# Weaving a half expert tile's up products into the down products of the tile before it

**Profiler page.** The page is one execution under the profiler, slowest core; times in us unless marked ns, Lnnn a source line. Parts: engine busy times, 40 slices in busy tenths (PEclk is TensorE's granted clock), DMA queues, the critical chain, the costliest instruction groups (busy, mean ns, idle before and its releaser), DMA issues.

```text
span 656.7 us, 18913 instructions
## 1 busy us (share of the span) xinstructions
PE 621.0 (95%) x5366; PEld 513.3 (78%) x5367; DVE 456.7 (70%) x1290; ACT 309.4 (47%) x562; POOL 288.3 (44%) x301
## 2 busy tenths in 40 slices
PE   1799999999999999999997989999999999999994
PEld 1589999999999999999985767777777777677772
DVE  4757676676766767768788777676776677776671
ACT  3757676676766744333342333233333343343331
POOL 3665665556556532131133434434434344434333
PEclk9999999999999999999998999999999999999998
DMA  8579797887887856466236544435434345344342
GB/s 283 178 259 323 283 311 266 278 292 246 309 277 269 295 163 238 154 204 184 70 79 162 103 70 66 64 57 79 67 55 74 54 73 77 60 67 81 51 55 32
DMA packets 84206, 103.55 MB, mean 158 GB/s; under 512 B 46093, under 2 KB 76363, under 8 KB 80843
## 3 DMA queue, kind: packets, MB, share of 16 engines
q1 hardware_dynamic: 71962, 85.78, 42.9%
q0 software_dynamic: 12064, 17.18, 14.6%
q10 hardware_dynamic: 144, 0.13, 0.1%
HBM read 74.36 MB, written 22.71 MB: 148 GB/s over the span
## 4 chain that ended last, share of the span: by engine, by line
PE 88%; DVE 4%; issue 2%; ACT 2%; DMA 2%; POOL 0%; DVEq 0%; SPq 0%; POOLq 0%; ACTq 0%
PE acc L1098 33%; PE tp L1203 22%; PE acc L1218 14%; PE tp L1083 11%; PE acc L1220 7%; DMA w2s<-in_x_dram 1%; DVE wst L837 1%; PE small L1110 1%; DVE hid L1005 1%; ACT w2s L476 1%; DMA out_dram<-adj_in,zi 1%; PE small L1120 1%; DVE adj_in L998 0%; ACT hid L482 0%; POOL out_dram L697 0%
## 5 line engine op out<-in xcount | busy, mean ns | idle before, releaser
L1098 PE MATMUL acc<-hid,adjT 128*128 128x256 f16 x2028 | 249.6, 274 | 0.0
L1098 PEld LDWEIGHTS acc<-hid,adjT 128*128 128x128 f16 x2028 | 196.0, 98 | 22.3
L1203 PE MATMUL tp<-adj_in,w1s 128*128 128x256 f16 (+1 forms) x1488 | 162.8, 266 | 2.5 <-issue 2.4
L1203 PEld LDWEIGHTS tp<-adj_in,w1s 128*128 x1488 | 138.8, 98 | 25.7 <-issue 4.7
L1218 PE MATMUL acc<-w2s,hid 128*128 x456 | 149.9, 379 | 2.5 <-issue 2.5
L697 POOL DMA_INDIRECT out_dram<-adj_in,zi x62 | 98.0, 1580 | 99.1 <-ACT adj_in L561 83.2
L872 DVE SCALAR_TENSOR_TENSOR adjT<-tp,adjT 128x640 f16<-128x640 f32 (+1 forms) x156 | 114.3, 734 | 36.7 <-ACT adjT L497 33.0
L497 ACT ACTIVATE adjT<-tp 128x640 f16<-128x640 f32 (+1 forms) x156 | 98.3, 631 | 72.8 <-PE tp L1083 71.9
L1220 PE MATMUL acc<-w2s,hid 128*128 x456 | 124.3, 273 | 0.0
L1083 PE MATMUL tp<-ident,adj_in 128*128 128x128 f32 x676 | 101.5, 277 | 18.7 <-DMA adj_in<-in_adj_dram 11.4
L547 ACT ACTIVATE hid<-adj_in 128x512 f16<-128x512 f32 x124 | 76.1, 628 | 82.4 <-DVE adj_in L998 82.1
(11 more groups left out here) (143 smaller groups left out, 422.1 us busy)
## 6 DMA issues: line engine op xcount, KB each, us to landing
adj_in<-in_adj_dram SPq DMA_DIRECT2D x24, 1663.5 KB, 8.9
wst<-in_L_ffn_W_dram SPq DMA_DIRECT2D x32, 512.0 KB, 4.3
adj_in<-in_L_ffn_b_dram SPq DMA_DIRECT2D x31, 128.0 KB, 3.5
out_dram<-xin SPq DMA_DIRECT2D x26, 128.0 KB, 3.2
xin<-in_x_dram SPq DMA_DIRECT2D x25, 128.0 KB, 2.0
x_rows<-x_rows SPq DMA_DIRECT2D x8, 260.0 KB
x_rows<-w1s POOLq DMA_DIRECT2D x7, 260.0 KB, 5.6
adj_in<-in_adj_dram SPq DMA_DIRECT2D x1, 1455.6 KB, 8.4
```

The lines of the kernel that those rows point to most:

```text
L1098: last = nc.tensor.matmul(acc[s][:, 0, :], adjT[:, g % NBUF, av, b * P:(b + 1) * P], hid[:, blk, hv, :], start=(blk == 0 and n == 0), stop ...
L1203: last = nc.tensor.matmul(h_ps[c // 2][:, c % 2, slots], w, xT[:, s, xv, k, slots], start=(k == 0 and n == 0), stop=(k == KD - 1 and n == 2))
```

**Starting point.**

- median of three runs: 659.47 us (658.91 to 661.73)
- the profiled execution's own time: 658.47 us
- its span in the trace: 656.7 us
- PE (TensorE matmul) busy: 621.0 us, 95%
- PEld (weight loads) busy: 513.3 us, 78%
- DVE (VectorE) busy: 456.7 us, 70%
- ACT (ScalarE) busy: 309.4 us, 47%
- POOL (GpSimd) busy: 288.3 us, 44%
- L1203, up products: x1488, 162.8 us
- L1218 and L1220, down products: x456 each, 149.9 and 124.3 us

**Task.**

```python
x = x + adj @ (layernorm(x) * gnn_W)                    # x: 3327 x 256, adj: 3327 x 3327
n = layernorm(x)
scores = n @ Wg + bg                                    # 8 experts
top, idx = top_k(scores, 2); weights = softmax(top)
h = relu(n @ W1[e] + b1[e])                             # 256 -> 1024, for each chosen expert e
y = h @ W2[e] + b2[e]                                   # 1024 -> 256
x = x + sum over the two experts of weights * y
```

**Modification.** In the early tiles only the last (t = 3), and in the loop without conditions every tile, now goes through `next_and_this`. It loads the code of tile t + 1. Where that is a whole tile, the order is as before, but the down products stand inside the same branch. Where it is a half tile, `woven` runs: after each three up products of tile t + 1 (one chunk, one k) comes one pair of down products of tile t, 16 pairs after 16 triples (for a half tile t, 8 pairs, after the triples with k = 0). The bodies of the two products are moved to `up_chunk` and `down_chunk` without other changes. The loop with tests is as before.

```diff
+            sure.all = True
+            if_used.all = False
             for t in range(EARLY):
                 body(t, t % 2, t // 2, sure)
...
+                def up_chunk(t, s, e, c, k, slots):
+
+                    for n, (wv, xv) in enumerate(((0, 0), (0, 1), (1, 0))):
+                        w = w1s[:, bass.ds(e, 1), wv, k, c * P:(c + 1) * P].rearrange("p a n -> p (a n)")
+                        last = nc.tensor.matmul(h_ps[c // 2][:, c % 2, slots], w, xT[:, s, xv, k, slots],
+                                                start=(k == 0 and n == 0), stop=(k == KD - 1 and n == 2))
+                    if c % 2 and k == KD - 1:
+                        last.then_inc(h_done, 1)
+
                 def up_halves(t, s, q, e, halves):
 
-                    slots = slice(0, halves * P)
                     pe.wait_ge(xT_ld[s], 16 * (q + 1))
                     for c in range(KH):
                         if c % 2 == 0:
                             need(pe, h32_rdy, KB * (t - 1) + c // 2 + 1)
                         for k in range(KD):
...
+                            up_chunk(t, s, e, c, k, slice(0, halves * P))
+
+                def down_chunk(t, s, e, halves, h, c):
+
+                    if h == 0 and c % 2 == 0:
+                        pe.wait_ge(h_lo, KB * t + c // 2 + 1)
+                    w = w2s[:, bass.ds(e, 1), c, :, :].rearrange("p a v d -> p (a v) d")
+                    if c == 0:
+                        need(pe, yb_rdy, NH * (t - 1) + h + 1)
+                    at = slice(h * P, (h + 1) * P)
+                    nc.tensor.matmul(acc[h][:, :, :], hsp[:, s, 0, c, at], w, start=(c == 0), stop=False,
+                                     skip_group_check=True)
+                    last = nc.tensor.matmul(acc[h][:, 1, :], hsp[:, s, 1, c, at], w[:, 0, :], start=False,
+                                            stop=(c == KH - 1), skip_group_check=True)
+                    if c == KH - 1:
+                        last.then_inc(y_done, NH // halves)
 
                 def down_halves(t, s, e, halves):
 
                     for h in range(halves):
                         for c in range(KH):
...
+                            down_chunk(t, s, e, halves, h, c)
+
+                def woven(u, q, e_up, t, s, e, halves):
+
+                    pe.wait_ge(xT_ld[1 - s], 16 * (q + s + 1))
+                    down_of = iter([(h, c) for h in range(halves) for c in range(KH)])
+                    for c in range(KH):
+                        if c % 2 == 0:
+                            need(pe, h32_rdy, KB * (u - 1) + c // 2 + 1)
+                        for k in range(KD):
+                            up_chunk(u, 1 - s, e_up, c, k, slice(0, P))
+                            if k < halves:
+                                down_chunk(t, s, e, halves, *next(down_of))
+
+                def next_and_this(u, t, s, q, v):
+
+                    w = load_code(u)
+                    with pe.If(w < E):
+                        up_halves(u, 1 - s, q + s, w.with_bounds(min_val=0, max_val=E - 1), NH)
+                        down(t, s, v)
+                    with pe.Else():
+                        in_halves(t, v, lambda e, halves: woven(
+                            u, q, (w - E).with_bounds(min_val=0, max_val=E - 1), t, s, e, halves))
 
                 def tile(t, s, q, have):
                     v = load_code(t)
+                    if have.all and (not isinstance(t, int) or t == EARLY - 1):
+                        next_and_this(t + 1, t, s, q, v)
+                        return
                     with have(t + 1) as u:
                         up(u, 1 - s, q + s, load_code(u))
```

**Forecast.** The prediction took TensorE to bound the kernel where the change acts. Weaving would gain 1.2 us a site, 4.9 us for four, with nothing charged for VectorE's delay, giving 654.5 us, range 651.5 to 659.0.

**Effect.** New time over old: 1.0083, so slower.

| | before | after |
|---|---|---|
| median | 659.85 us (657.37 to 661.73, 20 runs) | 665.44 us (660.84 to 668.9, 20 runs) |
| profiled span | 656.7 us | 663.0 us |
| granted TensorE clock over the span | 0.993 | 0.985 |
| packets of instruction queue q8, whole span | 20 | 22 |

The ratio is 1.0083, 95% interval 1.0067 to 1.0098: slower by 0.8%. The range of the prediction ended at 659.0 us.

What follows compares the result with a forecast made beforehand.

Steps and rivals of the forecast that it cites:

- What bounds the stage: Expert stage, 444 to 600 us: TensorE bounds, with 0.7 us idle put down to issue, so gain needs tighter packing.
- Why half ups are slow: Half tiles' up products: 94 ns each because the instruction queue falls behind on register operations; long down products would hide it.
- an estimate of 56: Half-width up products: with half the columns, each should stream in half of 113 ns, about 56 ns.
- The rival that nothing would be packed: Woven sites: a weight load may start only one product ahead, so weaving packs nothing; slower by over 0.5% had 0.09.
- The size of the gain: Four woven half-tile sites: two thirds of 1.8 us taken, 1.2 us a site, 4.9 us for four.
- This back-pressure: After each woven site: later hidden-layer results delay VectorE by about 5 us, with slack within two tiles; charged nothing.
- The strongest counter-case: Loop tiles: weaving packs nothing and longer jumps add 0.2 us to each of 20: 663.5 us; over 0.5% slower had 0.09.

**Why the prediction was wrong: the gain came, and the skipped code cost more.**

The prediction was 654.5 us, within 651.5 to 659.0; it came to 665.44 us.

**What bounds the stage: right, but for the first pass.** The prediction took TensorE as the bound. Its idle time in 444 to 600 us stayed near 1 us in both traces. When the loop is first entered, though, TensorE stood still for want of code (below).

**Why half ups are slow, and what weaving gives: right in kind.** It said that half-width up products lose time because TensorE's instruction stream, with its register operations, falls behind, and that long down products would hide this. Alone the half ups took 94 ns each, woven 55 ns each, against an estimate of 56. The rival that nothing would be packed is refuted. That the register operations are the reason is argued and not shown: no run takes them out, and the half ups in the written-out tiles, with 26 of them seen and not 31, took 72 ns each. As to a page's figure: the Trainium skill's page "TensorE: Matmul & The Clock Gate", section "Back-to-back issue gap", gives about 81 ns for each pair of a weight load and a matmul of 128 columns in a sustained stream. The trace has 94 ns for half ups with their register operations, and 55 ns for the same products in triples between long ones, so neither case here is at the page's figure.

**The size of the gain: 4.9 us said, 2.7 us found.** Three sites gave 1.06, 0.99 and 0.93 us with the tile behind each. Of the 1.46 us that the first of them won, about 0.4 us was given back behind it: the up products after the half tile's down products waited 0.2 to 0.4 us for VectorE, which gets the last of the half tile's hidden layer only when the woven site ends. This back-pressure was seen and charged at nothing. The fourth site, the one in the written-out tiles, cost 0.25 us: its half ups had taken only 3.47 us before, not 4.51, so 0.80 us was won (8.68 to 7.88 us), but the next up products started 1.05 us later than they could have, with a wait of 0.89 us for VectorE before them. One site was taken for four.

**The cost of the longer code: the step that failed.** The sum had no term for code that doesn't run. The gain mis-sized by 2.2 us would alone have left the time inside the range; this term, 8.3 us, took it out. The strongest counter-case did name a larger loop body with longer jumps, at 0.2 us for each of 20 tiles, 663.5 us, and held it together with a failed weaving. It isn't paid at each tile, and it hits with the weaving working. It is paid once: in the first pass of the loop TensorE stood still for 3.95 and 2.74 us between products (1.45 and 0.29 us in the kernel before), and the up products after each pause ran partly at the 1.2 GHz level, 6.91 and 6.88 us for what takes 5.24. Together that is 8.3 us of loss in three tiles.

**What shows it.** With the one woven variant that never runs on these inputs left out, and everything that runs left as it was, the kernel took 655.03 us, ratio 0.9924 (0.9907 to 0.994) to the kernel before: the change's loss became a gain of 0.8%. With the changed kernel's branches but the products apart it took 665.52 us, so the loss doesn't need the weaving. With nothing but a never-entered block of some 370 instructions a tile, and its test, put into the kernel before, it took 668.27 us against 660.7, with pauses of 1.99 and 2.84 us in the first pass; 2.3 us of the loss lie behind that pass, where the block's test costs time at the half tiles. The main cause of the measured outcome is thus code that TensorE doesn't run but that has to be brought in when the loop is first entered: 426 instructions are jumped over at the end of each whole loop tile, where the kernel before has 46.

**How it comes about.** The instruction queue moved eight packets of 16 KB in 362 to 412 us after and five before, and those around the pauses came 3.4 to 4.1 us apart (390.8, 394.2; then 401.5, 405.6, 409.0 us). Each of the two pauses ends 1.3 to 1.5 us after a packet. So do all five pauses of about 2 us or more in the kernels with the block and with the products apart: 1.3 us (twice), 1.4, 1.5 and 1.6 us after one. After 409 us none moved until 592 us, while the loop body of 2 x 644 instructions ran on without a pause put down to code: it is brought in once. The Trainium skill's page "Runtime: NRT & Kernel Launch", section "Instruction fetch mechanics", says that code is brought in by blocks of 16 KiB, 256 instructions, sequentially and ahead, and that a taken branch to a place outside what is there has to wait for the fetch. The trace agrees in the block size (0.13 MB in 8 packets) and in the pauses behind the jumps, but with the one woven variant left out the pause of 1.36 us came 11 products behind a jump, in code that runs straight on. The same page speaks of a window of two such blocks; here a body of about five blocks ran tile after tile without a packet, so for TensorE the trace goes with the 128 KiB that the page names for this engine. The packet counts say that skipped code is fetched too. The whole span has 20 packets before, 21 with a never-entered block of 240 instructions a tile added and 22 with the longer one, while what runs is the same but for the block's test; the changed kernel has 22.

**What stays open.** The loop body of 642 instructions a tile in which 286 are skipped at a tile's end lost 3.4 us in pauses where 644 with 426 skipped lost 6.1 to 6.7, so length of the body alone isn't the cause. But the first had 7 packets in 362 to 412 us and the others 8, so the number of blocks to bring in explains this as well as the length of the skipped stretch. With 414 skipped the first pause was 1.99 us and not 3.4, so how the jumps lie to the blocks' edges may play a part; no run shifts the code without adding to it. The slow clock behind the pauses came after both in the changed kernel, after the longer one (3.37 us) and not the shorter (2.75 us) with the products apart, and after the one of 2.84 us with the longer block. Why it came after 2.74 us in one kernel and not after 2.75 us in another is open. Its coming and going goes with the spread of the times after: the six executions with a granted clock of 0.988 or more took 660.84 to 664.01 us, the fourteen with 0.985 or less 664.76 to 668.9 us. Last, 0.82 us was lost ahead of the loop, without a known cause.

**What to carry to other kernels.**

Count what a branch adds in code that is skipped, not only in work that runs: a variant that never ran here cost 10.4 us, and leaving it out turned the change from 0.8% slower to 0.8% faster. (Without it the kernel doesn't serve inputs on which a half tile follows a half tile.) Look for pauses put down to issue in the first pass of a loop, with packets of the instruction queue beside them, and for a lower granted clock behind them. Short matmuls with register operations of their own are cheap between long ones, so weaving pays, but subtract what the consumer gives back when its input comes late.

**What the runs showed of the hardware.**

- Pauses of TensorE of 3.95 and 2.74 us were each followed by a stretch with the granted clock at 0.76 and 48 up products in 6.9 us instead of 5.24, so the pause of 3.95 us cost 5.6 us. In the other kernels pauses of 3.37 and 2.84 us were followed by 6.5 and 6.6 us; behind pauses of 2.75, 2.04 and 1.99 us the up products took 5.2 to 5.3 us.
- Around the pauses the blocks of 16 KB (256 instructions) came 3.4 to 4.1 us apart, and a tile's up products (134 instructions with their loads and register operations) take 5.24 us. Code that runs thus takes longer than its fetch, and skipped code takes no time in which the fetch could hide: an inference from these numbers.
- A test that never held, with its block, cost TensorE 2.2 us outside the first pass, mostly at the half tiles (4.66 us from the start of the half ups to the down products, and 4.52 before; 3.15 us for the half tile's down products until the next up product, and 2.60 before).
